# A four-layer graph network: ten of sixteen copies on VectorE, w0 loaded ahead of the second thread's x, and a new merge of the two threads

**Trace summary.** How to read it: one execution, slowest core, us unless ns; L and a number is a source line. 1 busy time by engine, 2 the same in 40 slices (tenths; PEclk the granted TensorE clock), 3 DMA queues, 4 the chain that set the end, 5 groups by cost and what they waited for, 6 DMA issues and landing times. The chain is left out here.

```text
span 296.2 us, 5429 instructions; the slowest of 8 cores (291.6 to 296.2 us)
## 1 busy us (share of the span) xinstructions
PE 249.7 (84%) x1812; PEld 159.0 (54%) x1812; DVE 205.6 (69%) x572; ACT 178.3 (60%) x462; POOL 110.4 (37%) x137
## 2 busy tenths in 40 slices
PE   6499999999999999988699977988989987997500
PEld 6379545454644646443556655665666655564400
DVE  1668673736537655967858975897876787689795
ACT  3506393445657553354277999995457999995100
POOL 1346949180645718157201220315020303207381
PEclk9869999999999999999979997999999999999755
DMA  5993000000000000000333420000134340000003
GB/s 129 304 335 138 3 1 0 3 0 0 2 0 0 2 0 0 2 0 0 90 91 89 107 55 1 3 0 2 43 85 106 92 106 2 2 3 0 0 1 142
DMA packets 7371, 14.38 MB, mean 49 GB/s; under 512 B 1968, under 2 KB 2096, under 8 KB 7216
## 3 DMA queue, kind: packets, MB, share of 16 engines
q1 hardware_dynamic: 7344, 14.04, 17.6%
HBM read 6.69 MB, written 1.05 MB: 26 GB/s over the span
## 5 line engine op out<-in xcount | busy, mean ns | idle before, releaser
L630 ACT ACTIVATE p_sb<-sp,s_min 128x256 f32<-128x256 f32 x128 | 64.1, 511 | 6.2 <-DVE s_min L802 6.2
L802 DVE CUSTOM_DVE_ANT_0 sp<-bank,neg_mask 128x256 f32<-128x256 f32 x128 | 48.1, 420 | 20.4 <-issue 17.6
L493 PE MATMUL bank<-ident,p_sb 128*128 128x128 f32 x256 | 40.3, 284 | 6.5 <-ACT pg L583 5.3
L923 POOL TENSOR_TENSOR rows<-rec,zero 128x128 f32<-128x128 f32 x32 | 12.4, 415 | 78.7 <-DVE rec L816 78.7
L493 PEld LDWEIGHTS bank<-ident,p_sb 128*128 128x128 f32 x256 | 29.7, 144 | 15.2 <-issue 7.5
L462 PE MATMUL bank<-ks,qs 96*128 96x256 f16 x128 | 24.8, 281 | 4.4 <-DVE s_min L802 2.7
L255 PE MATMUL bank<-af_hi,W_hi 128*128 128x512 f16 x72 | 27.3, 379 | 0.0
L256 PE MATMUL bank<-af_hi,W_lo 128*128 128x512 f16 x72 | 27.3, 379 | 0.0
L897 POOL TENSOR_TENSOR keep<-tz,hF 128x512 f32<-128x512 f32 x12 | 18.4, 1532 | 22.5 <-ACT tz L556 22.5
L630 ACT ACTIVATION_READ_ACCUMULATOR p_sb<-sp,s_min 128x1 f32 x128 | 26.0, 203 | 0.0
L583 ACT ACTIVATE pg<-bank 128x512 f32<-128x512 f32 x44 | 25.6, 595 | 0.4 <-PE bank L493 0.4
(11 more groups left out here) (132 smaller groups left out, 625.8 us busy)
## 6 DMA issues: line engine op xcount, KB each, us to landing
raw_b<-in_weights SPq DMA_DIRECT2D x1, 2304.0 KB, 17.9
qs<-q_hi SPq DMA_DIRECT2D x32, 64.0 KB, 2.0
ks<-k_hi SPq DMA_DIRECT2D x32, 64.0 KB, 2.0
raw_a<-in_weights SPq DMA_DIRECT2D x3, 512.0 KB, 9.8
rows<-in_x SPq DMA_DIRECT2D x4, 256.0 KB, 6.7
raw_a<-in_weights SPq DMA_DIRECT2D x4, 256.0 KB, 7.9
qs<-q_lo SPq DMA_DIRECT2D x16, 64.0 KB, 2.0
ks<-k_lo SPq DMA_DIRECT2D x16, 64.0 KB, 2.0
```

What stands on the lines that cost most here:

```text
L493: last = nc.tensor.transpose(T.PT[u % 2][:, i * P:(i + 1) * P], T.p_sb[:, u % 3, j, m * P:(m + 1) * P], ident[:, :])
L630: A(T.p_sb[:, n % 3, j, :], T.sp[:, n % 3, j, :], ACT.Exp, bias=T.s_min[:, n % 3, j:j + 1], scale=-1.0, accum_out=row_sum(T, n, j)).then_i ...
L802: V.tensor_tensor_reduce(out=T.sp[:, n % 3, j, :], in0=T.SC[:, j * N:(j + 1) * N], in1=neg_mask[:, L, unit(n)[4], :], scale=1.0 / (WS * WS ...
```

**Timings so far.**

| what | us |
|---|---|
| median of the timed runs (lowest, highest) | 299.64 (297.93, 300.08) |
| the profiled execution, its own time | 298.23 |
| its span on the slowest core (all cores) | 296.2 (291.6 to 296.2) |
| TensorE busy | 249.7 (84%) |
| VectorE busy | 205.6 (69%) |
| ScalarE busy | 178.3 (60%) |
| GpSimd busy | 110.4 (37%) |
| ScalarE busy in 165 to 180, 180 to 200 | 15.00, 19.81 |
| masked scores (VectorE), 128 of them | 48.1 |
| exponentials (ScalarE), 128 of them | 64.1, and 26.0 for their sums |

**Task.**

```python
x = _layernorm(x + L0(x))      # (adj @ x) @ W0 + b0
x = _layernorm(x + L1(x))      # gated recurrent graph layer, 3 steps, h starts as x:
    # a = adj @ h; av = [a, a]
    # z = sigmoid(w3 av + u3 h); r = sigmoid(w4 av + u3 h)
    # hv = tanh(w5 av + u5 (r*h)); h = (1-z)*h + z*hv
x = _layernorm(x + L2(x))      # 8 heads of 32, scores masked by adj, softmax, v, Wo
x = _layernorm(x + L3(x))      # the same with its own weights; o = o @ w_proj + b; o + LN(o)
# x: (32, 256, 256) f32, adj: (256, 256), all weights 256 wide
```

**Patch.**

`DVE_UNITS` has ten of the sixteen units in place of five; w0 is loaded ahead of both halves of the second thread's x; and all of `ORDER` but `sync` is new. Only its openings are shown.

```diff
-DVE_UNITS = (1, 4, 7, 10, 13)
+DVE_UNITS = (0, 1, 3, 5, 6, 8, 9, 11, 13, 14)
...
     tensor="""
-        w*1 0*18 1*6 0*9 1*9 0*4 1*12 0*29 1*4 0*13 1*32 0*8 1*3 0*12 1*3 0*1 1*1 0*2 1*3 0*9 1*9 0*3 1*5 0*3
...
+        w*1 0*6 1*6 0*12 1*9 0*9 1*3 0*4 1*9 0*32 1*3 0*3 1*1 0*7 1*24 0*8 1*8 0*6 1*3 0*6 1*7 0*9 1*9 0*16 1*17
...
     scalar="""
-        0*1 w*1 0*8 w*1 1*1 w*1 1*8 0*25 w*1 0*8 w*1 0*3 w*1 0*12 w*1 1*22 0*7 1*3 w*1 1*11 0*11 w*1 1*9 0*3 1*6
...
+        0*1 w*1 0*1 1*1 w*1 1*1 0*7 w*1 1*7 w*1 0*36 w*2 0*9 w*1 0*6 w*1 1*21 0*4 1*4 0*8 1*8 0*6 1*15 0*6 1*7
...
     vector="""
-        w*1 0*1 w*1 0*11 w*2 1*2 0*10 1*10 0*5 1*7 0*10 1*2 0*8 1*1 w*2 0*3 w*1 0*9 1*5 0*6 w*1 1*9 0*3 1*9 0*9
...
+        w*1 0*1 w*1 0*1 1*1 w*1 1*1 0*10 1*10 0*15 1*7 0*10 w*1 1*2 0*8 w*2 0*3 w*1 1*1 0*9 w*1 0*6 1*5 0*3 1*10
...
     gpsimd="""
-        w*1 0*2 1*2 0*31 w*1 0*1 w*1 1*22 w*2 1*1 0*32 w*1 1*9 0*15 1*32 0*3 1*4 0*30 1*14 0*15 1*33 0*3 1*12
...
+        w*1 0*2 1*2 w*1 0*32 w*1 1*22 w*2 1*9 0*32 1*1 0*15 1*36 0*3 w*1 1*11 0*31 1*3 0*17 1*48 0*52 1*57 0*5
...
             load_x(TH[0], 0)
             load(0)
             load_x(TH[0], 1)
+            load(1)
             load_x(TH[1], 0)
             load_x(TH[1], 1)
-            load(1)
             load_rows(0, 1, b0_loaded)
```

More of the change, by code:

```diff
@@ L92 @@
-        1*3 0*5 1*6 0*1 1*2 0*4 1*1 0*2 1*3 0*2 1*2 0*1 1*5 0*7 1*1 0*1 1*1 0*3 1*3 0*14 1*9 0*8 1*3 0*3 1*36
-        0*26 1*26""",
-    scalar="""
-        0*1 w*1 0*8 w*1 1*1 w*1 1*8 0*25 w*1 0*8 w*1 0*3 w*1 0*12 w*1 1*22 0*7 1*3 w*1 1*11 0*11 w*1 1*9 0*3 1*6
[L96 to L101, removed]
@@ L102 @@
-    vector="""
-        w*1 0*1 w*1 0*11 w*2 1*2 0*10 1*10 0*5 1*7 0*10 1*2 0*8 1*1 w*2 0*3 w*1 0*9 1*5 0*6 w*1 1*9 0*3 1*9 0*9
[L104 to L109, removed]
+        w*1 0*6 1*6 0*12 1*9 0*9 1*3 0*4 1*9 0*32 1*3 0*3 1*1 0*7 1*24 0*8 1*8 0*6 1*3 0*6 1*7 0*9 1*9 0*16 1*17
@@ new lines @@
+        0*3 1*12 0*8 1*3 0*6 1*4 0*3 1*3 0*12 1*8 0*1 1*1 0*8 1*5 0*3 1*3 0*6 1*3 0*1 1*6 0*8 1*1 0*1 1*11 0*11
+        1*3 0*1 1*3 0*9 1*1 0*2 1*2 0*1 1*1 0*5 1*9 0*15 1*12 0*3 1*8 0*5 1*3 0*1 1*3 0*3 1*3 0*3 1*3 0*3 1*3
+        0*3 1*9 0*4 1*3 0*2 1*3 0*3 1*3 0*5 1*2 0*1 1*1 0*3 1*3 0*5 1*5 0*3 1*1 0*3 1*4 0*3 1*2 0*13 1*3 0*1 1*7
+        0*8 1*4 0*3 1*20 0*13 1*6 0*17 1*11 0*15 1*13 0*3 1*11 0*3 1*3 0*5 1*3 0*1 1*3 0*3 1*3 0*5 1*8 0*1 1*1
+        0*4 1*3 0*5 1*3 0*3 1*2 0*3 1*3 0*1 1*1 0*1 1*2 0*3 1*1 0*3 1*3 0*1 1*2 0*2 1*1 0*3 1*6 0*3 1*3 0*14 1*7
@@ new lines @@
+        0*8 1*5 0*3 1*36 0*26 1*26""",
+    scalar="""
+        0*1 w*1 0*1 1*1 w*1 1*1 0*7 w*1 1*7 w*1 0*36 w*2 0*9 w*1 0*6 w*1 1*21 0*4 1*4 0*8 1*8 0*6 1*15 0*6 1*7
+        0*9 1*11 w*1 0*12 1*3 0*4 1*6 w*1 0*2 1*9 0*9 w*1 1*9 0*3 1*9 0*10 w*1 1*9 w*1 0*5 w*1 0*3 1*6 0*9 1*6
+        0*9 1*1 w*1 0*1 1*5 0*8 1*3 0*3 1*16 0*21 1*2 w*1 0*1 w*1 1*1 0*8 1*11 0*22 1*22 0*3 1*8 0*4 1*3 0*2 1*3
+        0*3 1*3 0*3 1*3 0*4 1*3 0*3 1*8 0*3 1*3 0*4 1*2 0*2 1*3 0*3 1*1 0*4 1*3 0*1 1*1 0*1 1*1 0*4 1*3 0*2 1*2
+        0*7 1*5 0*9 1*4 0*7 1*24 0*24 1*15 0*8 1*1 0*12 1*24 0*11 1*8 0*2 1*3 0*1 1*3 0*6 1*3 0*3 1*3 0*3 1*3
+        0*6 1*7 0*3 1*3 0*2 1*1 0*6 1*3 0*3 1*5 0*1 1*2 0*3 1*1 0*4 1*1 0*1 1*4 0*1 1*2 0*7 1*5 0*9 1*2 0*7 1*40
+        0*34 1*34""",
@@ new lines @@
+    vector="""
+        w*1 0*1 w*1 0*1 1*1 w*1 1*1 0*10 1*10 0*15 1*7 0*10 w*1 1*2 0*8 w*2 0*3 w*1 1*1 0*9 w*1 0*6 1*5 0*3 1*10
+        0*10 1*11 0*2 w*1 0*1 1*15 0*6 1*3 0*8 1*9 0*3 1*4 0*18 1*17 0*9 1*9 0*4 1*9 0*14 1*9 0*3 w*2 1*4 w*1
+        0*12 1*5 0*6 1*1 w*1 1*8 0*10 w*1 0*3 1*3 0*11 1*9 0*1 1*3 0*8 1*3 0*1 1*3 0*8 1*12 0*3 1*1 0*6 1*12
+        0*12 1*9 0*3 1*8 0*4 1*3 0*2 1*3 0*1 1*3 0*4 w*1 0*2 w*1 0*2 1*9 0*4 1*3 0*3 1*3 0*2 1*3 0*6 1*4 0*3 1*2
+        0*4 1*4 0*2 1*2 0*8 1*7 0*16 1*2 0*1 1*3 0*3 1*4 0*5 1*4 0*3 1*4 0*1 1*7 0*6 1*1 0*9 1*19 0*8 1*1 0*9
+        1*15 0*9 1*9 0*3 1*8 0*3 1*3 0*3 1*3 0*3 1*3 0*9 1*9 0*4 1*3 0*5 1*3 0*6 1*6 0*5 1*1 0*1 1*4 0*1 1*1 0*2
+        1*3 0*4 1*3 0*3 1*1 0*1 1*5 0*17 1*3 0*3 1*4 0*5 1*2 0*1 1*4 0*2 1*10 0*9 1*17 0*1 1*3 0*2 1*5 0*1 1*3
+        0*1 1*13 0*5 1*6 0*4 1*4""",
@@ L110 @@
     gpsimd="""
-        w*1 0*2 1*2 0*31 w*1 0*1 w*1 1*22 w*2 1*1 0*32 w*1 1*9 0*15 1*32 0*3 1*4 0*30 1*14 0*15 1*33 0*3 1*12
-        0*33 1*3 0*19 1*31 0*5 1*21 0*51 1*56 0*13 1*12 0*12 1*1 0*12 1*12 0*30 1*12 0*8 1*30 0*48 1*57 0*24
-        1*11 0*13 1*1 0*29 1*24 0*12 1*29 0*1 1*13 0*7 1*7""",
+        w*1 0*2 1*2 w*1 0*32 w*1 1*22 w*2 1*9 0*32 1*1 0*15 1*36 0*3 w*1 1*11 0*31 1*3 0*17 1*48 0*52 1*57 0*5
+        1*51 0*76 1*1 0*12 1*23 0*30 1*13 0*8 1*38 0*49 1*48 0*12 1*1 0*24 1*24 0*29 1*12 0*12 1*30 0*1 1*12 0*7
@@ L114 @@
+        1*7""",
     sync="""
```

**Predicted.** The opening was taken as bound by a chain, the middle by TensorE, attention by ScalarE. 299.6 - 3.5 (opening) - 1.5 (attention) = 294.6, taken as 295.0 us for seam losses, range 290.5 to 299.5.

**After the run.** The edit cost 5.3% of the run time.

| | before | after |
|---|---|---|
| median of the runs (lowest, highest), us | 299.77 (297.93, 300.08) | 315.03 (314.88, 315.14) |
| ratio after to before (95% interval) | | 1.0532 (1.0442 to 1.0622) |
| profiled execution, its span on the slowest core | 298.23, 296.2 | 315.02, 313.0 |
| spans of its eight cores | 291.6 to 296.2 | 279.1 to 313.0 |

Slower by 5.3%, where 295.0 us and a range of 290.5 to 299.5 had been forecast. The cores of the changed kernel don't agree, and this is the number that has to be understood: in each of its executions some neighbouring pairs of cores (0 and 1, 2 and 3, ...) ran at a lower granted clock, and others didn't. This is the view of the cores of the kernel after: span, mean granted TensorE clock.

A forecast was written before the change was run, and what follows sets the result against it.

The forecast's parts named there:

- TensorE stays warm once its hole is filled, and as it is 96% busy behind it, the gain is carried on: Opening and the stretch after: w0 work of 5 us shrinks towards 2.6 if warm; TensorE busy 38.42 of 40 us keeps the gain.
- The second thread's products fill TensorE's hole of 3.70 us, and the w0 stage runs warm: Opening, 10.77 to 14.47 us: the wait for w0's low half takes 2.9 us of products; w0 work then may run warm.
- Worth 3.5 us, opening: Opening: net gain of 3.5 us, after ScalarE evicts the first thread's product about 1 us later.
- w0 loaded first is ready 1 us sooner: Opening: with w0 loaded ahead of the second thread's x, its halves are ready about 1 us sooner.
- The recurrence is as before: Stretch after the opening: TensorE 96% busy (38.42 of 40 us) carries the opening's gain on; no gain of its own summed.
- a small loss at the seams: New merge: loses a little at its seams, so 294.6 us was taken as 295.0.
- Ten copies on VectorE give 1.5 us, as the limit passes to VectorE: Attention: 20 of 64 copies leave ScalarE; at most 1 us, perhaps nothing, late, 1.5 us earlier; together about 1.5 us.
- The way to slower: VectorE delays scores and softmax, 304 us: Attention: nearly full VectorE delays both threads, 20 copies at 0.69 us each, giving 304 us; slower by over 1% had chance 0.12.

**Why the prediction of 295.0 us was wrong.**

The main cause. The change made the kernel itself 3 to 4% faster, and its new opening made it likely that TensorE's granted clock falls to 0.81 (full speed is 1.00) on pairs of neighbouring cores: two or three of the four pairs fell in each of five executions (12 of 20 pairs). As the time is that of the slowest core, all of them took 315 us. Shown by: in one execution cores with the same program took 279.1 to 283.6 us at a mean clock of 0.97 and 313.0 us at 0.83; with zeros in the low halves of the weights, and the same instructions and order, none of 16 pairs fell and it took 286.5 us, where before took 298.1 on that chip; with the opening's merge and load order put back and all else changed, it took 287.5 us, one pair of 16 fallen; with only the opening changed, 7 of 16 pairs fell and it took 313.5 us. Over all kernels run, 19 of 21 executions with the new opening on all engines took over 308 us, and 3 of 48 with the old one.

So two things were wrong, in opposite directions: the clock's fall, which the sum held at nothing, cost 29 us on the slowest core; and the schedule's own gain was some 11.5 us (286.5 against 298.1 us) where 5 had been summed up.

- *TensorE stays warm once its hole is filled, and as it is 96% busy behind it, the gain is carried on.* This is the step that failed: the sum took a granted clock of 1.00 for all that follows, and had no term for a lower one. On core 5 the clock fell to 0.81 at about 36 us while TensorE was busy without a gap, stayed there for 162 us, came back to 1.00 for 25 us and fell again. The forecast knew the two levels 0.50 and 1.00, which are all that the core read before had shown, and no third; it had read one core of a run without a fall.
- *The second thread's products fill TensorE's hole of 3.70 us, and the w0 stage runs warm.* Half right. The w0 stage runs warm: at 14.5 to 17 us the granted clock is 1.00 on all eight cores, where it had been 0.50 to 0.64 on six. But the hole was not filled: on five of eight cores the second thread's products had themselves to wait, on core 2 0.93 and 1.89 us for the low halves of that thread's x, and w0 began at 16.1 to 16.7 us, before at 14.5 on that core; only on three did it begin at 12.8 to 13.0 us.
- *Worth 3.5 us, opening.* Mis-sized, at about 1 us. On core 2, undisturbed, the first product of w4 began at 33.0 us, before at 34.3; the latest core of each kernel had 33.6 and 34.3. The one execution with only the opening changed and no fall took 296.6 us, before 298.1; and all but the opening, without a fall, took 287.1 to 287.7 us, with the opening and zeros 286.5. Warmth alone gave as much: before with zero products in the hole was 0.3% (0.0 to 0.6%) faster, about 1 us. And the idle time moved behind w0: in 25 to 35 us TensorE is busy 8.85 of 10 us, before 9.99.
- *w0 loaded first is ready 1 us sooner.* No effect shows: with the old load order in the new merge the undisturbed cores took 282.9 us, with the new 282.7.
- *The recurrence is as before.* Wrong in the other direction: the new merge closed its gaps, 39.79 of 40 us busy where it had been 38.42. From the first product of w4 in the recurrence (33.0 us, before 34.3) to the first of the attention layers' projections (126.5 us, before 132.7) core 2, undisturbed, took 93.5 us, and 98.4 us before. The new merge was taken for a small loss at the seams; it was a gain of nearly 5 us.
- *Ten copies on VectorE give 1.5 us, as the limit passes to VectorE.* It did pass (33.14 of 35 us busy, ScalarE 31.49), but the gain is larger: from the first scores to the end of the span an undisturbed core took 144.8 us, before 150.3, so 5.5 us; and within the new merge, five units in place of ten cost about 8 us. How much of the 5.5 us is the copies' and how much the merge's stays open, as the ten units were not run in the old merge. The bound by busy time of one window held the window's other work fixed, though an order made for ten units starts more of it (302 matmuls in 225 to 260 us; 281 before, 260 with five units in the new merge).
- *The way to slower: VectorE delays scores and softmax, 304 us.* Not it. The changed kernel's cores without a fallen clock took at most 283.9 us, before's slowest 296.2.

The Trainium skill's page "TensorE: Matmul & The Clock Gate", section "Seeing it yourself", tells of a limit on peak current that takes a die to 13/16 of the clock, 1.95 GHz, when a third core of it does dense matmuls, holds it while the load lasts, and isn't tripped by operands that are all zero. The traces agree on the value (0.81 is 13/16). On the data they agree and go further: zeros in one of three products with the weights and adj were enough for no fall in 16 pairs. They differ in three things, and there the measurement decides. Pairs of neighbouring cores fell, not dies (cores 4 and 5 at 36 us, their neighbours 6 and 7 only at 198.5). Eight cores with dense matmuls mostly did not fall (17 of 132 pairs of before did). And a fall ended though TensorE worked on: core 5 was back at 1.00 after 162 us and busy 17.27 of the 20 us from 200 to 220. That current is what it answers to is the page's word; the runs show that it answers to the data and to the opening.

What stays open: which part of the opening's merge brings it. It isn't the load order (10 of 24 pairs fell without it), nor the w0 stage at 1.00 (1 of 44 pairs), nor the ten units (8 of 24 without them), nor the dense recurrence (1 of 16). With TensorE's row alone put back 5 of 24 pairs fell, and four of six executions took over 318 us, which decides nothing, as that mixture had a hole of its own. More work on VectorE and GpSimd beside a busy TensorE isn't enough by itself: with the old opening and all else changed core 1 had TensorE, VectorE and GpSimd busy 4.00, 3.64 and 3.26 of 4 us from 16 to 20 us, at 1.00, and didn't fall; with only the opening changed core 0 had 4.00, 3.33 and 2.90 in the same 4 us and fell at 20 us. A guess, not tested, is left: in the new opening the second thread's products and both w0 stages follow each other closely.

**What to carry to other kernels.**

Look at span and clock of every core ahead of any row of one core: where equal programs end 30 us apart, the cause isn't in the schedule alone that the slowest core shows. A new order can lose more by a fallen clock than it gains, most of it where TensorE is the limit (19.7 of the 29.4 us here arose ahead of attention); so time the parts of a new merge one by one, as the part that gained least here, the opening with about 1 us, brought the loss, and the rest alone gave 3.5%. Zeros in part of the operands, with the order untouched, told such a fall from a bad schedule in four executions here, and they priced the schedule too (the output is then not right, so it serves for measuring alone). And count executions: before itself fell in 11 of 33, so one run of a kernel says little about its falls.

**What the runs showed of the hardware.**

- A granted clock of 0.81 exists beside 0.50 and 1.00. In the traces it begins with TensorE fully busy and no idle time ahead of it (6 us on core 5 of the changed kernel, 4 us on core 0 with the new opening alone), in a pair of neighbouring cores at once; in some executions several pairs, in others none.
- It outlasts what began it, and early falls had nearly one length. In the four traces that hold one, of kernels with four different orders or unit counts, it began at 20 to 21 us (in the changed kernel at 36) and lasted 159 to 162 us on each of 16 cores by the trace's record of the clock; TensorE then went on at 1.00 (for 25 us in the changed kernel, to 0.81 again behind them).
- In the changed kernel cores 6 and 7 fell at 198.5 us as cores 4 and 5 came back to 1.00; 25 us later those fell again, and all four were at 0.81.
- It depends on the data of the products: 0 of 16 pairs fell with zeros in the low halves, 8 of 24 and 7 of 16 in kernels with the new opening on the same chip.
- What a fall costs differs widely: against cores that didn't fall, some 19 us with only the opening changed, 24 us with five units in the new merge, 25 us with the old load order in it, and 29 us in the changed kernel, where it came twice. Most falls of before cost some 6 us (300.9 us where 294.7 is usual), the dearest 22 us (315.9 us); no trace shows when those came.
